# Attention and ternary feed-forward block: groups of 256 tokens with packed keys instead of tiles of 128 with masked pairs

### What is the reference?

```python
def _layernorm(x, axis=-1, eps=1e-05):
    m = jnp.mean(x, axis=axis, keepdims=True)
    v = jnp.var(x, axis=axis, keepdims=True)
    return (x - m) / jnp.sqrt(v + eps)

# x, ctx: (16, 64, 256); B, S, D, H = (4, 512, 256, 16); HD = 16
Q = (_layernorm(x) @ Wq.T + bq).reshape(bs, sl, H, HD)
K = (ctx @ Wk.T + bk).reshape(bs, sl, H, HD)
V = (ctx @ Wv.T + bv).reshape(bs, sl, H, HD)
score = jnp.einsum('bshd,bsgd->bshg', Q, K)
weight = jax.nn.softmax(score, axis=-1)
attn = jnp.einsum('bshg,bsgd->bshd', weight, V).reshape(bs, sl, nf)
x = x + jnp.tanh(g_xattn[0]) * (attn @ Wo.T + bo)

def activation_quant(x):
    scale = 127.0 / jnp.clip(jnp.max(jnp.abs(x), axis=-1, keepdims=True), EPS, None)
    return jnp.clip(jnp.round(x * scale), -128.0, 127.0) / scale
def weight_quant(w):
    scale = 1.0 / jnp.clip(jnp.mean(jnp.abs(w)), EPS, None)
    return jnp.clip(jnp.round(w * scale), -1.0, 1.0) / scale
def bitlinear(x, w):
    return jnp.einsum('bsd,od->bso', activation_quant(x), weight_quant(w))
x = x + jnp.tanh(g_ffn[0]) * bitlinear(relu(bitlinear(_layernorm(x), w1)), w2)   # inner size 1024
```

### What was edited?

- Four groups of 256 tokens instead of eight tiles of 128. Within a group 128 partitions hold two tokens each; the host orders x and the context accordingly, and sends them also transposed, so x and the context come in several layouts.
- The keys of a token pair lie side by side in the 32 contraction rows, and each query has zeros where the other token's key lies: a product of 32 query columns (16 heads of two tokens) with 16 key columns gives only wanted scores. There is no mask and no padded softmax.
- The mean of the first norm is taken out of Wq once (column means subtracted); the reciprocal deviation scales the q product on its way out of PSUM. q, k and v leave PSUM on ScalarE, and GpSimd adds the biases and writes the padded layout.
- The 32x32 transposes write with a stride, so each small operand of TensorE is contiguous. The weights-times-v product is made of 32x32 by 32x16 products straight from v_t and p_t.
- The second norm's difference is formed on ScalarE (`u2`, two calls a group, then `y2`, two calls). Hidden values are kept as bfloat16 around 128.
- Buffers are double (inputs: one per group), the loops are unrolled, and the feed-forward of a group lags by one group. Twelve `keep_warm` products are left, all at the start.

The diff is a rewrite of the whole kernel; this is its core.

```diff
-NQ = 4
-NC = 4
-NB = NQ * NC
-BW = 32
+NS = 4
+ST = 256
...
-                    nc.vector.tensor_scalar(xn[:], x_ln[:], mv1[:, 0:1], rstd1[:], ALU.subtract, ALU.mult).then_inc(xn_ok, 1)
-                        last = nc.tensor.transpose(ps_xT[:, k * P:(k + 1) * P], xn[:, k * P:(k + 1) * P], ident)
-                    nc.tensor.matmul(ps, ones_bf[:], bias_parts[:, part, :], start=False, stop=True).then_inc(done_sem, 1)
...
+            def column_means():
+                pe.wait_ge(consts_ok, 10)
+                pe.wait_ge(ld_wq, 16)
+                for k in range(KC):
+                    last = nc.tensor.matmul(ps_mean, mean_of[:], wq_sb[:, k, :], start=(k == 0), stop=(k == KC - 1))
+                last.then_inc(mean_mm, 1)
+            def centre_weights():
+                dve.wait_ge(mean_mm, 1)
+                nc.vector.tensor_tensor(wq_c[:], wq_sb[:], ps_mean.unsqueeze(1).to_broadcast([P, KC, D]), ALU.subtract).then_inc(wq_ok, 1)
+                    nc.scalar.activation(q_raw[i % 2][:, s, :], ps_q[:, s, :], ACT.Copy, scale=rstd1[i][:, s:s + 1]).then_inc(q_raw_ok, 1)
...
+            def query_bias(i):
+                if i == 0:
+                    pool.wait_ge(ld_bq, 16)
+                if i <= 1:
+                    pool.wait_ge(pads_ok, 4)
+                if i >= 2:
+                    pool.wait_ge(q_t_ok, i - 1)
+                pool.wait_ge(q_raw_ok, 2 * (i + 1))
+                nc.gpsimd.tensor_tensor(
+                    spread(q_pad[i % 2]),
+                    q_raw[i % 2][:].rearrange("p s (h d) -> p s h d", h=H),
+                    bq_sb[:].rearrange("p (h d) -> p h d", h=H).unsqueeze(1).to_broadcast([P, 2, H, HD]),
+                    ALU.add).then_inc(q_pad_ok, 1)
...
-                    nc.vector.transpose(q_t[:].rearrange("p t h -> p h t"), q_pad[:]).then_inc(q_t_ok, 1)
+                nc.vector.transpose(q_t[i % 2][:].rearrange("p r c -> p c r"), blocks(q_pad[i % 2])).then_inc(q_t_ok, 1)
-                    nc.vector.transpose(k_t[:].rearrange("p t h -> p h t"), k_pad[:]).then_inc(k_t_ok, 1)
+                nc.vector.transpose(k_t[i % 2][:].rearrange("p r g -> p g r"), k_sb[i % 2][:].rearrange("p g s d -> p g (s d)")).then_inc(k_t_ok, 1)
-                    nc.vector.transpose(v_t[:].rearrange("p t h -> p h t"), v_pad[:]).then_inc(v_t_ok, 1)
+                nc.vector.transpose(v_t[i % 2][:].rearrange("p r c -> p c r"), blocks(v_pad[i % 2])).then_inc(v_t_ok, 1)
...
-            def scores_of(first, end):
-                for n in range(first, end):
-                    for j in range(4):
-                        for q in range(NQ):
-                            r = slice(32 * q, 32 * q + 32)
-                            last = nc.tensor.matmul(ps_s[32 * j:32 * j + 32, q, n * BW:(n + 1) * BW],
-                                                    block_of(q_t, n, j)[r], block_of(k_t, n, j)[r], start=True, stop=True)
+            def score(i):
+                pe.wait_ge(q_t_ok, i + 1)
+                pe.wait_ge(k_t_ok, i + 1)
+                if i >= 1:
+                    pe.wait_ge(o_tm_ok, i)
+                for u in range(8):
+                    for j in range(4):
+                        for q in range(4):
+                            rows = slice(32 * q, 32 * q + 32)
+                            last = nc.tensor.matmul(ps_a[32 * j:32 * j + 32, q, 16 * u:16 * u + 16],
+                                                    q_t[i % 2][rows, 4 * u + j, :], k_t[i % 2][rows, 4 * u + j, :],
+                                                    start=True, stop=True)
...
-            def weights_times_v(first, end):
-                for n in range(first, end):
-                    last = nc.tensor.matmul(ps_pv[:, n * BW:(n + 1) * BW], v_bd[:, n, :], p_t[:, n, :], start=True, stop=True)
-                return last
-                        last = nc.tensor.transpose(ps_vT[:, n * P:(n + 1) * P], cols, ident)
-                        last = nc.scalar.activation(v_diag(j), v_blocks(j), ACT.Copy)
+            def weights_times_v(i):
+                pe.wait_ge(p_t_ok, i + 1)
+                pe.wait_ge(v_t_ok, i + 1)
+                for q in range(4):
+                    for s in range(2):
+                        for u in range(4):
+                            for j in range(4):
+                                rows = slice(32 * j, 32 * j + 32)
+                                col = 128 + 16 * (2 * q + s)
+                                last = nc.tensor.matmul(ps_a[32 * u:32 * u + 32, j, col:col + 16],
+                                                        v_t[i % 2][rows, 8 * q + 2 * u + s, :],
+                                                        p_t[i % 2][rows, 4 * q + u, 16 * s:16 * s + 16],
+                                                        start=True, stop=True)
...
+            keep_warm(ps_a[:, 0, :], 12)
+            keys(0)
+            column_means()
+            queries(0)
+            values(0)
+            for i in range(NS):
+                score(i)
+                if i + 1 < NS:
+                    keys(i + 1)
+                if i > 0:
+                    tokens_T(i - 1)
+                if i + 1 < NS:
+                    values(i + 1)
+                if i > 0:
+                    hidden(i - 1, 0)
+                    hidden(i - 1, 1)
+                weights_times_v(i)
+                if i > 0:
+                    hidden_T(i - 1, 0)
+                if i + 1 < NS:
+                    queries(i + 1)
+                attention_T(i)
+                if i > 0:
+                    hidden_T(i - 1, 1)
+                    feed(i - 1, 0)
+                outputs(i)
+                if i == 0:
+                    weight_total()
+                if i > 0:
+                    feed(i - 1, 1)
+            m = NS - 1
+            tokens_T(m)
+            hidden(m, 0)
+            hidden(m, 1)
+            hidden_T(m, 0)
+            feed(m, 0)
+            hidden_T(m, 1)
+            feed(m, 1)
...
+            first_stats(0)
+            centre_weights()
+            key_T(0)
+            query_T(0)
+            value_T(0)
+            first_stats(1)
+            for i in range(NS):
+                centred_scores(i)
+                if i > 0:
+                    tokens(i - 1)
+                denominators(i)
+                if i + 2 < NS:
+                    first_stats(i + 2)
+                weights_T(i)
+                if i == 0:
+                    gated_bias()
+                if i > 0:
+                    hidden_scales(i - 1, 0)
+                    hidden_scales(i - 1, 1)
+                attention_rows(i)
+                if i + 1 < NS:
+                    key_T(i + 1)
+                    value_T(i + 1)
+                    query_T(i + 1)
+                if i > 0:
+                    result(i - 1, 0)
+                second_residual(i)
+                if i > 0:
+                    result(i - 1, 1)
+                token_scales(i)
+                if i == 0:
+                    weight_scales()
+                    round_weights(0, w1_f, w1_abs_ok, w1_rounded)
+                    round_weights(1, w2_f, w2_abs_ok, w2_rounded)
+            m = NS - 1
+            tokens(m)
+            hidden_scales(m, 0)
+            hidden_scales(m, 1)
+            result(m, 0)
+            result(m, 1)
```

### What did one profiled run look like?

The page is one execution under the profiler, slowest core; times in us unless marked ns, Lnnn a source line. Parts: engine busy times, 40 slices in busy tenths (PEclk is TensorE's granted clock), DMA queues, the critical chain, the costliest instruction groups (busy, mean ns, idle before and its releaser), DMA issues. The chain is left out here.

```text
span 137.4 us, 4631 instructions
## 1 busy us (share of the span) xinstructions
PE 117.8 (86%) x1748; PEld 81.4 (59%) x1761; DVE 109.4 (80%) x252; ACT 78.2 (57%) x156; POOL 29.5 (21%) x61
## 2 busy tenths in 40 slices
PE   4979399999689999988898879987898897998972
PEld 1345376776547787666667656766576654754330
DVE  3674648779977879999999999999999998585611
ACT  0444449589456862695269427932893288257290
POOL 5200212155021230422043104410442007002000
PEclk9999959999955599999999999999999999999998
DMA  4977811011102001021102110211100200100101
GB/s 110 300 296 256 265 39 38 5 39 42 41 5 69 15 11 65 5 76 38 38 0 76 38 38 4 73 38 38 38 1 5 76 5 5 38 0 5 38 0 38
DMA packets 7547, 7.92 MB, mean 58 GB/s; under 512 B 813, under 2 KB 7213, under 8 KB 7534
## 3 DMA queue, kind: packets, MB, share of 16 engines
q1 hardware_dynamic: 7312, 7.47, 17.0%
q10 hardware_dynamic: 222, 0.27, 0.8%
HBM read 6.69 MB, written 1.05 MB: 56 GB/s over the span
## 5 line engine op out<-in xcount | busy, mean ns | idle before, releaser
L554 PE MATMUL bank<-p_t,v_bd 128*64 128x32 f32 x256 | 18.1, 226 | 4.0 <-DVE p_t L921 4.0
L554 PEld LDWEIGHTS bank<-p_t,v_bd 128*64 128x64 f32 x256 | 16.4, 140 | 7.4 <-DVE p_t L921 6.0
L525 PE MATMUL ps_s<-ones_bf 128*128 128x512 bf16 x43 | 13.0, 446 | 1.8 <-POOL round_c L325 1.8
L435 ACT ACTIVATE v_bd<-bank 32x256 f32<-32x256 f32 x32 | 12.0, 375 | 3.7 <-PE bank L652 3.4
L562 PEld LDWEIGHTS ps_s<-k_t,q_t 32*32 32x32 f32 x1024 | 10.3, 106 | 5.4 <-issue 5.2
L357 POOL TENSOR_TENSOR ve<-mv,eps_c 128x1 f32<-128x1 f32 x8 | 2.4, 303 | 50.3 <-DVE mv L833 45.0
L427 ACT ACTIVATE aT<-bank 128x256 f32<-128x256 f32 x8 | 3.1, 382 | 17.8 <-PE bank L644 17.8
L562 PE MATMUL ps_s<-k_t,q_t 32*32 32x32 f32 x1024 | 12.3, 206 | 0.0
L540 PE MATMUL bank<-wk_sb,ctx_sb 128*128 128x256 f32 x32 | 10.4, 455 | 2.1 <-ACT h_r L441 2.1
L669 PE MATMUL bank<-wo_sb,aT 128*128 128x256 f32 x32 | 9.9, 436 | 0.0
L540 PE MATMUL bank<-wq_sb,xnT 128*128 128x256 f32 x32 | 9.1, 408 | 0.7 <-ACT xnT L451 0.7
(11 more groups left out here) (105 smaller groups left out, 265.3 us busy)
## 6 DMA issues: line engine op xcount, KB each, us to landing
x_ln<-x_dram SPq DMA_DIRECT2D x8, 128.0 KB, 2.2
ctx_sb<-ctxT_dram SPq DMA_DIRECT2D x8, 128.0 KB, 2.1
w_f<-w1T_dram SPq DMA_DIRECT2D x1, 1024.0 KB, 7.5
x_r<-x_dram SPq DMA_DIRECT2D x8, 128.0 KB, 2.2
w_f<-w2T_dram SPq DMA_DIRECT2D x2, 512.0 KB, 6.3
out_dram<-o_sb SPq DMA_DIRECT2D x8, 128.0 KB, 1.7
wv_sb<-wvT_dram SPq DMA_DIRECT2D x1, 256.0 KB, 4.5
wk_sb<-wkT_dram SPq DMA_DIRECT2D x1, 256.0 KB, 4.7
```

The costliest lines, as they stand in the source:

```text
L435: last = nc.scalar.activation(v_diag(j), v_blocks(j), ACT.Copy)
L525: nc.tensor.matmul(ps_bank, ones_bf[:], ones_bf[:].unsqueeze(1).to_broadcast([P, 4, P]), start=True, stop=True)
L554: last = nc.tensor.matmul(ps_pv[:, n * BW:(n + 1) * BW], v_bd[:, n, :], p_t[:, n, :], start=True, stop=True)
```

### How fast was the old version?

| | before |
|---|---|
| time, median of three runs | 138.75 us (137.32 to 138.9) |
| span of the profiled execution | 137.4 us |
| PE (TensorE matmul) busy, share, instructions | 117.8 us, 86%, 1748 |
| DVE (VectorE) busy | 109.4 us, 80%, 252 |
| ACT (ScalarE) busy | 78.2 us, 57%, 156 |
| POOL (GpSimd) busy | 29.5 us, 21%, 61 |
| HBM read, written | 6.69 MB, 1.05 MB |

### What happened to the run time?

The kernel now needs 4.2% more time.

The changed kernel took 144.66 us, the median of four runs (143.62 to 147.31), against 138.78 us for the kernel before: ratio 1.0425, 95% interval 1.0328 to 1.0521. The forecast was 118 us. The executions of one kernel differ by some per cent with the clock that they were granted, and the profiled one is the slowest of the four, 147.31 us (span 144.6 us at a mean clock of 0.748, the others 140.9 to 143.5 us at 0.764 to 0.78), so up to 3.7 us of what its trace shows is its own; the ratios that have an interval are taken without such slow executions.

What follows compares the result with a forecast made beforehand. VectorE was taken to bound the loop: first exponential at about 19 us, a first group of 25, two groups at 21.5, fourth exponential at about 87, then 31 us, giving 118 us, range 107 to 131.

Steps and rivals of the forecast that it cites:

- VectorE bounds the loop: Steady loop: VectorE, busy about 26.4 of 27.2 us for two tiles before, would need 19.3 us per group of 256 tokens.
- stays just under that: Loop: TensorE, losing bias products and the x and v transposes, would work slightly less than VectorE's 19.3 us a group.
- holes of 1 to 3 us a group: Loop: TensorE's order, one lag of feed-forward and the softmax chain through GpSimd leave holes; 1 to 3 us allowed.
- The time table: Whole kernel: first exponential about 19 us, first group about 25, two more at 21.5, fourth exponential about 87, then 31 us.
- first to second: First group: about 25 us, as weight rounding on VectorE and two ScalarE sign passes precede the second exponential.
- the 21.5 us of a group: Loop: each of two further groups takes 21.5 us, within 21 to 22 us from VectorE's work plus holes.
- The first exponential at 19 us, "much as now": Start of kernel: first exponential at about 19 us, much as before, with more input bytes but no x transpose.
- The tail of 31 us: After the fourth exponential: 31 us, for the last group's attention output and a whole feed-forward with nothing to overlap.
- The strongest way to end slower: TensorE's clock falls with twelve warming products instead of 68; 30 us a group, 142 us; slower given 0.08.

### Why was the prediction wrong?

**The main cause.** The change makes TensorE's small products in eight runs of 128 float32 products, 512 instructions each, and TensorE's instructions do not arrive that fast. A block of 256 instructions came 3.45 us after the one before at the closest and was used up in 1.26 us, so every run was torn by holes of about 2 us, 22.3 us in all, on the chain from the scores to the softmax and from the softmax to the attention output. With operands read as bfloat16 (half the instructions for the same products) and TensorE kept busy for the time saved, the kernel took 125.57 us, 0.897 of the time before instead of 1.0425. That is some 20 us (0.1455 x 140), with 1.5 us of holes instead of 22.3 us. The same with less work on TensorE, without the filler, gave 126.8 us; so the work in the small products was not what cost the time. Part of the 20 us came through the clock, whose mean rose from 0.748 to 0.862: against a kernel with all its float32 instructions and a mean clock of 0.852 the gain was 14.7 us. That the instructions were late, and not the operands slow, shows in the float32 kernels: the hole keeps its place in the count of instructions when other products are put in, and each hole of the changed kernel ends 1.2 to 1.6 us after a packet of 16 KB of instructions has landed.

**"VectorE bounds the loop": failed, though its work fell even further than forecast.** The forecast summed 19.3 us of VectorE work a group. In the two steady groups it was 16.7 and 16.3 us of 25.2 and 26.2 us, so the sum was some 3 us too high; the rows that it names kept their prices (1955 ns for 1,024 columns transposed, 691 ns for a softmax pass of 128x512), and which term was too high is open. VectorE was busy two thirds of the stretch from 48 to 104 us (36.7 of 56 us), because it waits for the small products: over the span 8.2 us ahead of the maximum and 11.4 us ahead of the attention output's transpose `o_tm`.

**TensorE "stays just under that", with holes of 1 to 3 us a group: this step failed.** By busy time TensorE did stay there, 19.1 and 19.4 us in the steady groups. But the forecast priced products by the time of their records and left out how many instructions a run has in a row. The weights times v went from 256 matmul records to 1,024, and the scores' 64-record runs, which had longer products between them, became runs of 256. TensorE's holes alone were 4.5 to 8.0 us a group (5.91 + 2.04 us in the first, 2.39 + 2.13 us in the third), and VectorE stood idle 8.5 and 9.8 us in a steady group where 1 to 3 us were allowed.

**The time table.** With the small products read as bfloat16, which halves their instructions, and then with TensorE's time put back by useless products, the fourth exponential starts at 86.9 and 85.6 us, where 87 us was forecast:

| us | forecast | changed | bfloat16, half the instructions | the same, time put back |
|---|---|---|---|---|
| first exponential starts | 19 | 26.5 | 19.7 | 22.1 |
| first to second | 25 | 27.2 | 24.9 | 23.7 |
| second to third | 21.5 | 25.2 | 20.8 | 19.8 |
| third to fourth | 21.5 | 26.2 | 21.5 | 20.0 |
| fourth to the end of the span | 31 | 39.6 | 36.7 | 37.3 |

That the 21.5 us of a group come out so well is in part luck. With half the instructions VectorE worked 16.7 and 16.2 us of 20.8 and 21.5 us: its work was some 3 us under the 19.3 us of the forecast, and its waits, 4.2 and 5.3 us, made up for that where 1 to 3 us were allowed. It did not bound the loop there either.

**The first exponential at 19 us, "much as now": missed by 7.5 us.** Of these 5.91 us are the first hole. It is longer than the others because the block of instructions had to come while the DMA engines carried input: with the loads of w1 and all behind it held back, the block's packet began at 16.72 us instead of 21.42 us and the hole was 2.23 us. That the kernel then took 154.89 us has another cause, an input of VectorE's list that came 10.91 us late.

**The tail of 31 us: a term that was mis-sized.** It is 39.6 us, and 36.7 us with half the instructions, where no hole falls into it. So some 6 us were missing in the forecast of the chain itself. The 3 us more are not parted: a hole of 1.90 us stands in the tail, and this execution is the slowest of its kernel. One part of the tail is the clock: the last feed-forward's hidden products took 3.19 us at the low level and 1.89 us in a kernel that fills TensorE's waits there with useless products, whose tail was 36.2 us with a hole of 2.29 us in it.

**The strongest way to end slower was named as TensorE's clock, with 30 us a group and 142 us.** The time came close to it and the clock did fall (to 0.50 to 0.58 in several windows), but it is the smaller cause. Filling the waits outside the runs of small products with useless products raised the mean clock to 0.852, and that kernel took 140.25 us, 1.011 of the time before: 4.4 us back, known to some 3 us, of the 26.7 us that the forecast missed. At nearly the same mean clock, 0.862, the kernel with half the instructions and the time put back was 14.7 us faster. Holes and clock are not independent: putting 128 useless products in the middle of the runs, with the float32 products as they were, raised the mean clock to 0.883, cut the holes within the runs to 7.3 us and made the kernel 7.8 us faster (138.25 us, 0.9869).

**What stays open.** How much of those 7.8 us is the clock and how much the fetch that goes on beside the filler was not parted. Shorter runs are not the only thing that kept the kernel before free of holes: no instruction packet began from 56.58 to 105.88 us, while its loop ran, so a changed kernel written as a loop is the obvious rival remedy, and it was not tried. That the halved kernel rounds its operands (their upper 16 bits are read) changes no count and no wait; a kernel that halves the instructions at full precision was not tried.

### What carries over to other kernels?

Price small products on TensorE by instructions in a row as well as by time: here a run that needs more than 256 instructions within some 3.5 us stopped for the next block, and "issue" idle in the middle of one group of equal products is how it shows. Spread such products between longer ones early enough that the chain does not wait for the longer ones instead, or make them with fewer instructions; here operands of two bytes halved the count, at the price of half their bits. Before unrolling a loop, count what it makes TensorE fetch: the loop here, once in, ran without a new block, the unrolled kernel needed 18. Loads that run at the same time make the instruction block later still, but holding them back pays only if nothing in another engine's list waits for them.

### What did the runs show of the hardware?

- The holes stand at counts of instructions. The first came after 181 matmuls of the scores; after 128 + 8 + 44 = 180 with a projection in between, after 128 + 16 + 37 = 181 with filler in between, and after 165 with 16 products placed ahead.
- A block of 256 instructions came 3.45 us after the one before when TensorE ran ahead of it, both in the changed kernel (59.37 to 62.82 us) and with the waits filled (42.98 to 46.43 us); once there it took 3.73 us (56.47 to 60.20 us). In the changed kernel work went on 1.2 to 1.6 us after a block's packet had landed.
- With the DMA engines busy over the whole stretch the first hole was 5.91 us and its packet began 3.3 us after TensorE had stopped; with the loads held back the hole was 2.23 us and the packet was under way before TensorE stopped (16.72 against 17.10 us).
- In the kernel before no instruction packet began from 56.58 to 105.88 us, while its loop ran.
- 128 matmuls of 32x32 by 32x16 float32, with 128 loads, took 1.26 us, some 10 ns a matmul, though each is shown with a mean of about 200 ns: their busy time said nothing of the pace at which they ate instructions.
